# The first attention's entry: order of loads, two geometry staging buffers, order of projections, products and sines

**Trace summary.** How to read it: one execution, slowest core, us unless ns; L and a number is a source line. 1 busy time by engine, 2 the same in 40 slices (tenths; PEclk the granted TensorE clock), 3 DMA queues, 4 the chain that set the end, 5 groups by cost and what they waited for, 6 DMA issues and landing times.

```text
span 801.4 us, 15608 instructions
## 1 busy us (share of the span) xinstructions
PE 654.5 (82%) x4716; PEld 488.2 (61%) x4716; DVE 527.6 (66%) x1610; ACT 473.2 (59%) x1365; POOL 221.8 (28%) x324
## 2 busy tenths in 40 slices
PE   0565989999999999999789999988878878863761
PEld 0243767777778777878766776755554645543540
DVE  4543767777877777757756778767888788752220
ACT  2144777676777777665426778667866667630220
POOL 2311101111111110000335665222243354323354
PEclk9986999999999999999999999989999899865895
DMA  8312222222222222222108100000000000002222
GB/s 271 89 29 42 52 49 55 56 56 56 56 51 51 50 52 54 51 49 50 38 4 306 23 0 1 1 11 7 5 19 10 17 20 14 6 26 62 34 20 20
DMA packets 57121, 37.29 MB, mean 47 GB/s; under 512 B 6981, under 2 KB 54510, under 8 KB 56432
## 3 DMA queue, kind: packets, MB, share of 16 engines
q1 hardware_dynamic: 53744, 34.55, 18.1%
q0 software_dynamic: 3328, 2.13, 1.9%
HBM read 15.63 MB, written 5.32 MB: 26 GB/s over the span
## 4 chain that ended last, share of the span: by engine, by line
PE 45%; DVE 13%; SPq 12%; ACT 9%; issue 9%; DMA 7%; POOL 2%; DVEq 0%; ACTq 0%; POOLq 0%
SPq L1454 10%; PE D L1887 7%; PE S L634 4%; PE O L634 3%; PE O L1887 3%; ACT kZ L844 3%; DMA G<-Gc 3%; DMA out_dram<-pad 3%; PE A L1020 3%; ACT Gc L1586 3%; PE S L1020 3%; PE A L1887 2%; PE T L1937 2%; PE T L1063 2%; PE S L1887 2%
## 5 line engine op out<-in xcount | busy, mean ns | idle before, releaser
L1607 ACT ACTIVATE Pe<-S,nmx 128x128 f32<-128x128 f32 x256 | 74.1, 389 | 70.9 <-DVE nmx L1805 70.7
L844 ACT ACTIVATE kZ<-kZ,nmx 128x128 f32<-128x128 f32 x256 | 81.8, 395 | 57.3 <-DVE nmx L920 57.3
L1887 PE MATMUL D<-pad,Wblk 32*128 32x512 f32 x128 | 69.1, 661 | 14.7 <-ACT Gc L1586 14.5
L1887 PEld LDWEIGHTS O<-Vs,PT 128*128 128x128 f32 x512 | 66.6, 194 | 21.0 <-issue 14.8
L1887 PE MATMUL O<-Vs,PT 128*128 128x65 f32 x512 | 66.3, 273 | 11.4 <-DVE Os L1772 11.4
L1887 PE MATMUL T<-pad,Wblk 32*128 32x512 f32 x128 | 69.1, 661 | 0.0
L1529 POOL TENSOR_TENSOR rstd<-mv,epst 128x1 f32<-128x1 f32 x16 | 7.7, 480 | 206.3 <-DVE mv L1739 206.3
L781 POOL TENSOR_TENSOR pad<-rowM,hm_rel 128x512 f32<-128x512 f32 x32 | 33.2, 1057 | 91.4 <-ACT rowM L815 74.6
L1613 ACT COPY PT<-T 128x512 f32<-128x512 f32 x63 | 38.4, 609 | 29.9 <-PE T L1937 29.9
L1760 DVE TENSOR_TENSOR kZ<-A,bk 128x256 f32<-128x256 f32 x64 | 26.9, 421 | 42.6 <-ACT qS L1577 42.6
L1829 DVE SCALAR_TENSOR_TENSOR Pe<-G,Pe 128x512 f32<-128x512 f32 x64 | 44.1, 689 | 14.4 <-ACT Pe L1607 10.7
(11 more groups left out here) (243 smaller groups left out, 1770.0 us busy)
## 6 DMA issues: line engine op xcount, KB each, us to landing
G<-Gc SPq DMA_DIRECT2D x256, 64.0 KB
ctxS<-ctxT_dram SPq DMA_DIRECT2D x32, 64.0 KB, 2.3
slot_rows<-blank SPq DMA_DIRECT2D x1, 1048.0 KB, 7.6
pad<-slot_rows SPq DMA_DIRECT2D x8, 131.0 KB, 2.8
pad<-rel_bias_dram SPq DMA_DIRECT2D x1, 1024.0 KB, 4.7
pad<-mask_dram SPq DMA_DIRECT2D x1, 1024.0 KB, 6.9
G<-W_e_dram SPq DMA_DIRECT2D x1, 1024.0 KB, 8.9
G<-V_e_dram SPq DMA_DIRECT2D x1, 1024.0 KB, 12.3
```

Of the source, the lines that this page charges most:

```text
L844: last = nc.scalar.activation(P4[g][:, j, :], P4[g][:, j, :], ACT.Exp, bias=nmx[:, g % 2, j:j + 1])
L1607: last = nc.scalar.activation(Pe[g % 2][:, j, :], bS[g % 2][:, 128 * j:128 * j + 128], ACT.Exp, bias=nmx[:, g % 2, j:j + 1])
L1887: return M(o, l, r, start=start, stop=stop)
```

**Old kernel.**

| | before |
|---|---|
| time, median of three runs | 803.06 us |
| time of the profiled execution | 803.53 us |
| span of the profiled execution | 801.4 us |
| mean granted TensorE clock | 0.926 |
| TensorE matmul busy | 654.5 us (82%) |
| VectorE busy | 527.6 us (66%) |
| ScalarE busy | 473.2 us (59%) |
| GpSimd busy | 221.8 us (28%) |
| first spread of the geometry issued at | 51.20 us |
| first spread of batches 1, 2, 3, 4 issued at | 74.95, 96.34, 118.26, 140.38 us |
| chain of waits: share of the issuing of the spreads on the SP queue | 10% |

**Computes.**

```python
def _L0_xattn_ref(queries, keys, values, boxes, Wq, bq, Wk, bk, Wv, bv, Wo, bo, Wg, bg):
    emb = box_relational_embedding(boxes)        # log distances, times 100, sin and cos: 8 numbers for each pair
    g = relu(einsum('bnmd,hd->bhnm', emb, Wg) + bg[None, :, None, None])
    q = (queries @ Wq.T + bq)...                 # 16 heads of 64
    k = (keys @ Wk.T + bk)...
    v = (values @ Wv.T + bv)...
    a = einsum('bhqd,bhkd->bhqk', q, k) / sqrt(64)
    mn = softmax(log(clip(g, 1e-06, None)) + a, axis=-1)
    out = einsum('bhqk,bhkd->bqhd', mn, v).reshape(b, nq, H * D_V)
    return out @ Wo.T + bo
x = x + tanh(g_xattn[0]) * _L0_xattn_ref(_layernorm(x), ctx_1024, ctx_1024, boxes, ...)
x = x + tanh(g_ffn[0]) * _L0_ffn_ref(_layernorm(x), ...)       # nested attention
x = x + tanh(g_xattn[1]) * _L1_xattn_ref(_layernorm(x), ctx_1024, ctx_1024, mask, ...)
x = x + tanh(g_ffn[1]) * _L1_ffn_ref(_layernorm(x), ...)       # eight experts
```

**Change tried.** The SP queue loads in another order: boxes, then the first two batches of `X`, `bq`, `bk`, the first context, the three projection weights, `bv`, the three geometry constants, the second context, and after these the rest of `X`, `bo`, `WoT` and the later box rows. The 21 loads of the later stages' weights are issued behind the first spread. The staging tile is doubled: `Gcs[par]` is `Gc` or a free part of `pad`, with semaphores for each parity and half. In the entry, VectorE prepares the rows of batches 0 and 1 first and builds `Wblk` after the first angles; TensorE no longer waits for all weights, and puts each projection ahead of the geometry product of the same group; ScalarE evicts projections before products, takes the second sines at g = 3, and the logs of batches 2 and 3 after both. The angles of batch 2 and the later box rows move behind the first row maximum. The diff leaves out the renaming and moving of semaphores in the later stages.

```diff
--- before.py
+++ after.py
@@ -207,7 +207,7 @@
         s_V = sem("s_V"); s_Ve = sem("s_Ve"); s_st = sem("s_st"); s_mv = sem("s_mv"); s_var = sem("s_var")
         s_rstd = sem("s_rstd"); s_h = sem("s_h"); s_ctx = [sem("s_ctx0"), sem("s_ctx1")]
         s_rs = sem("s_rs")
-        s_gd = [sem("s_gd0"), sem("s_gd1")]
+        s_gd = [[sem(f"s_gd{i}{half}") for half in range(2)] for i in range(2)]
         s_x1 = sem("s_x1")
         s_out = sem("s_out")
 
@@ -218,6 +218,7 @@
                  for i in range(2)] for j in range(2))
         Ra = Eflat[:, 2048:2560].rearrange("p (c m) -> p c m", c=NC)
         E = [Eflat[:, 2560 + 1024 * i:3584 + 1024 * i].rearrange("p (f c m) -> p f c m", f=2, c=NC) for i in range(2)]
+        Gcs = [Gc[:], Eflat[:, 8192:10240].rearrange("p (r e) -> p r e", r=NR)]
         Kb = KR[:, 0, 0:512].rearrange("p (c m) -> p c m", c=NC)
 
...
@@ -1413,35 +1415,50 @@
 
         @block.sync
         def _(sp):
+            sp.dma_start(pn[:], A["box_pn"]).then_inc(s_ldb, 16)
+            sp.dma_start(kind[:], A["kind"]).then_inc(s_ldb, 16)
+
+            def box_part(part, s_part):
+                sp.dma_start(valM[:, part, :], A["box_row"][0][:, part, :]).then_inc(s_part, 16)
+                sp.dma_start(rowM[:, part, :], A["box_row"][1][:, part, :]).then_inc(s_part, 16)
+
+            box_part(slice(0, EARLY), s_ldb)
             sp.dma_start(ident[:], A["ident"]).then_inc(s_ld, 16)
             sp.dma_start(graw[:], A["gates"].partition_broadcast(128)).then_inc(s_ld, 16)
-            sp.dma_start(pn[:], A["box_pn"]).then_inc(s_ldb, 16)
-            sp.dma_start(kind[:], A["kind"]).then_inc(s_ldb, 16)
-
-            for part, s_part in ((slice(0, EARLY), s_ldb), (slice(EARLY, B), s_ldr)):
-                sp.dma_start(valM[:, part, :], A["box_row"][0][:, part, :]).then_inc(s_part, 16)
-                sp.dma_start(rowM[:, part, :], A["box_row"][1][:, part, :]).then_inc(s_part, 16)
-            sp.dma_start(X[:], A["x"].rearrange("b t d -> t b d")).then_inc(s_ldx, 16)
-            for dst, name in ((wrep, "wg"), (delta, "delta"), (bgp, "bg"), (WqT, "WqT"), (WkT, "WkT"), (WvT, "WvT"),
-                              (WoT, "WoT"), (bq, "bq"), (bk, "bk")):
-                sp.dma_start(dst[:], A[name]).then_inc(s_ldw, 16)
-            sp.dma_start(bvb[:], A["bv"].partition_broadcast(128)).then_inc(s_ldw, 16)
+            tokens = A["x"].rearrange("b t d -> t b d")
+            sp.dma_start(X[:, 0:2, :], tokens[:, 0:2, :]).then_inc(s_ldx, 16)
+            sp.dma_start(bq[:], A["bq"]).then_inc(s_ldx, 16)
+            sp.dma_start(bk[:], A["bk"]).then_inc(s_ldx, 16)
+
+            def first_ctx(n):
+                sp.dma_start(ctxS[n][:], A["ctxT"][:, n:n + 1, :].rearrange("d a t -> d (a t)")).then_inc(s_ctx[n], 16)
+
+            first_ctx(0)
+            for dst, name in ((WqT, "WqT"), (WkT, "WkT"), (WvT, "WvT")):
+                sp.dma_start(dst[:], A[name]).then_inc(s_ldq, 16)
+            sp.dma_start(bvb[:], A["bv"].partition_broadcast(128)).then_inc(s_ldq, 16)
+            for dst, name in ((wrep, "wg"), (delta, "delta"), (bgp, "bg")):
+                sp.dma_start(dst[:], A[name]).then_inc(s_ldg, 16)
+            first_ctx(1)
+            sp.dma_start(X[:, 2:B, :], tokens[:, 2:B, :]).then_inc(s_ldw, 16)
             sp.dma_start(bob[:], A["bo"].partition_broadcast(128)).then_inc(s_ldw, 16)
-
-            for st in (NEST, REL):
-                n = st.name
-                for dst, name in zip(st.W + [st.bq, st.bk, st.hm], ("Wq", "Wk", "Wv", "Wo", "bq", "bk", "hm")):
-                    sp.dma_start(dst[:], A[f"{name}_{n}"]).then_inc(st.s_w, 16)
-                for dst, name in ((st.bv, "bv"), (st.bo, "bo")):
-                    sp.dma_start(dst[:], A[f"{name}_{n}"].partition_broadcast(128)).then_inc(st.s_w, 16)
-            sp.dma_start(nwb[:], A["norm_wb"]).then_inc(NEST.s_w, 16)
-            sp.dma_start(wideT[:], A["wideT"]).then_inc(NEST.s_w, 16)
-            sp.dma_start(wide[:], A["wide"]).then_inc(NEST.s_w, 16)
+            sp.dma_start(WoT[:], A["WoT"]).then_inc(s_ldw, 16)
+            box_part(slice(EARLY, B), s_ldr)
+
+            def later_weights():
+                for st in (NEST, REL):
+                    n = st.name
+                    for dst, name in zip(st.W + [st.bq, st.bk, st.hm], ("Wq", "Wk", "Wv", "Wo", "bq", "bk", "hm")):
+                        sp.dma_start(dst[:], A[f"{name}_{n}"]).then_inc(st.s_w, 16)
+                    for dst, name in ((st.bv, "bv"), (st.bo, "bo")):
+                        sp.dma_start(dst[:], A[f"{name}_{n}"].partition_broadcast(128)).then_inc(st.s_w, 16)
+                sp.dma_start(nwb[:], A["norm_wb"]).then_inc(NEST.s_w, 16)
+                sp.dma_start(wideT[:], A["wideT"]).then_inc(NEST.s_w, 16)
+                sp.dma_start(wide[:], A["wide"]).then_inc(NEST.s_w, 16)
 
             def load_ctx(n, par, known):
 
-                if known is None or known >= 2:
-                    wait(sp, s_V, vjob(n - 3, 3) + 1)
+                wait(sp, s_V, vjob(n - 3, 3) + 1)
                 sp.dma_start(ctxS[par][:], A["ctxT"][:, bass.ds(n, 1) if not isinstance(n, int) else slice(n, n + 1), :]
                              .rearrange("d a t -> d (a t)")).then_inc(s_ctx[par], 16)
 
@@ -1451,14 +1468,13 @@
 
                 wait(sp, s_P, (b1 - 1) * 4)
                 for h in range(NH):
-                    sp.dma_start(G[par][:, h, :], Gc[NQ * h:NQ * h + NQ].rearrange("n r e -> n (r e)")).then_inc(s_gd[h // 8], 16)
-
-            load_ctx(0, 0, 0)
-            load_ctx(1, 1, 1)
+                    sp.dma_start(G[par][:, h, :], Gcs[par][NQ * h:NQ * h + NQ].rearrange("n r e -> n (r e)")).then_inc(s_gd[par][h // 8], 16)
 
             def body(b, par, known, it):
 
                 spread(b, par, known)
+                if known == 0:
+                    later_weights()
                 if known is None or known + 2 <= LAST:
                     load_ctx(b + 2, par, None if known is None else known + 2)
             over_batches(sp, body)
@@ -1466,6 +1482,9 @@
 
             sp.wait_ge(s_x1, B)
             sp.wait_ge(s_G, 2 * B)
+            for i in range(2):
+                for half in range(2):
+                    sp.wait_ge(s_gd[i][half], B // 2 * GD)
             sp.dma_start(bias1, A["rel_bias"]).then_inc(REL.s_w, 16)
             sp.dma_start(mrow.bitcast(I32), A["mask"].partition_broadcast(128)).then_inc(REL.s_w, 16)
 
@@ -1568,7 +1587,8 @@
                 wait(act, s_G, (n - 1) * 2)
                 nc.scalar.activation(E[par][:, 0], R[par], ACT.Sin, scale=SHARP)
                 nc.scalar.activation(E[par][:, 1], Ra, ACT.Sin, bias=quarter[:], scale=-SHARP).then_inc(s_sin, 1)
-                nc.scalar.preload_act_table_set("natural_log_exp_and_others")
+                if not isinstance(n, int) or n > 0:
+                    nc.scalar.preload_act_table_set("natural_log_exp_and_others")
 
             def evict_qk(b1, par, g):
                 act.wait_ge(s_qk, b1 * 4 + (g + 1))
@@ -1578,25 +1598,27 @@
                                                 bias=bq[:, t:t + 1], scale=DK ** -0.5)
                 last.then_inc(s_qke, 1)
 
-            def evict_g(b1, r):
+            def evict_g(b1, par, r, it):
                 act.wait_ge(s_G, b1 * 2 + (r // 2 + 1))
-                if r == 0 and (not isinstance(b1, int) or b1 > 0):
-                    for i in range(2):
-                        wait(act, s_gd[i], b1 * GD)
-                nc.scalar.activation(Gc[:, r, :], (bG, bY1)[r % 2][:, :], ACT.Identity, bias=bgp[:]).then_inc(s_Ge, 1)
+                if r == 0 and (not isinstance(b1, int) or b1 > 1):
+                    for half in range(2):
+                        wait(act, s_gd[par][half], it * GD)
+                nc.scalar.activation(Gcs[par][:, r, :], (bG, bY1)[r % 2][:, :], ACT.Identity, bias=bgp[:]).then_inc(s_Ge, 1)
 
             logs(0, 0)
             logs(1, 1)
             sines(0, 0)
             act.wait_ge(s_wb, 1)
+            act.wait_ge(s_ldg, 48)
             for g in range(4):
-                evict_g(0, g)
+                if g == 3:
+                    sines(1, 1)
                 evict_qk(0, 0, g)
-                if g == 1:
-                    sines(1, 1)
-                    logs(2, 0)
-                elif g == 2:
-                    logs(3, 1)
+                if g < 2:
+                    evict_g(0, 0, 2 * g, 0)
+                    evict_g(0, 0, 2 * g + 1, 0)
+            logs(2, 0)
+            logs(3, 1)
 
             def body(b, par, known, it):
                 for g in range(4):
@@ -1613,8 +1635,8 @@
                         nc.scalar.copy(PT[(g - 1) % 2][:].rearrange("p j q -> p (j q)"),
                                        bP[:, :]).then_inc(s_Te, 1)
                     if g < 2 and (known is None or known < LAST):
-                        evict_g(b + 1, 2 * g)
-                        evict_g(b + 1, 2 * g + 1)
+                        evict_g(b + 1, 1 - par, 2 * g, it + par)
```

(114 more changed lines are left out.)

**Effect.** The changed kernel took 780.89 us, median of four runs (769.72 to 787.52), against 806.23 us for the kernel before, median of four (803.02 to 813.38). What is said of the first attention is not touched by that: from 55 to 340 us it had the full granted clock, and the stretch from its last spread to its end took 44.24 us against 44.16 before.

The account below looks back on a forecast made before the run. The prediction took the kernel to be bound, where the change acts, by its entry and then by one staging buffer. It summed 803 - 26 (first transposition earlier) - 1 (second buffer) to 776 us, range 768 to 788.

Parts of the forecast that it names:

- The loads in order of need: Entry: the first sines, not the weights, gate the first geometry product, at about 21.5 us.
- The way from the first product to the first spread: Entry: product steps, evictions and one projection take about 12 us; first spread near 33.5 instead of 51.20, about 17.5 earlier.
- The first transposition of the first batch: TensorE, batch 0: comes near 46 instead of 72.02, about 26 us earlier.
- The 11.00 us stall of TensorE: TensorE idle before 68.31, as the second geometry eviction waits for the first spread to land; forecast to be gone.
- The second spread: Behind the 21 later weight loads, some 10 us of issuing: starts near 57.5, just in time.
- The mis-sized term: After the entry, with TensorE the limit: a second buffer recovers a little of the rest, 1 to 3 us in sum.
- The sum: Whole kernel: 803 - 26 - 1 gives 776 us; the first spread's lead was put at about 17.5 us.
- the 27 of the forecast: The gain taken off in the sum 803 - 26 - 1: 26 at the first transposition, 1 for the second buffer.
- The rival: Lower clock for busier TensorE, 0.79 over ten batches: loses about 57 us, gives 833 us; slower by over 1% 0.02.

**Why the prediction was right, and which of its terms was mis-sized.**

The kernel became faster by 25 us (806.23 to 780.89); 776 us had been forecast, within 768 to 788. A spread below is the 16 DMAs that copy the staging tile of one batch into `G`. The main cause is the second staging buffer. Put alone into the kernel before, it ended the first attention 20.3 us earlier (419.36 to 399.10) and brought the time from 805.73 to 786.10 us. Taken out of the changed kernel, it ended it 18.2 us later (388.66 to 406.83), with a time of 791.25 us. The entry, with its order of loads and of work, gave the other 10.4 to 12.5 of the 30.7 us by which the first attention ends earlier. Such marks, from one trace of each kernel, differ by up to 2.1 us where the program is the same; that is less than the distance between the two parts.

- The loads in order of need. The forecast said that the sines instead of the weights would gate the first geometry product, at about 21.5 us. It came at 21.63, where it had been 29.17. The late loads were only part of the old delay: VectorE waited no more than 0.39 us for the last of them before it built `Wblk`, had spent the time before on the later batches' box rows (1.81 and 1.02 us), and normalized the tokens only afterwards. What its new order gives by itself was not measured. With the old order of loads put back, the first attention ended 7.2 us later, since TensorE waited 9.34 us for the first context.
- The way from the first product to the first spread. The forecast was 12 us, with the spread at 33.5; measured were 10.5 us and 32.11. With the old order of TensorE and ScalarE put back, the spread came at 44.80 and the end 9.3 us later.
- The first transposition of the first batch, forecast near 46 and 26 us earlier, came at 47.90, 24.1 us earlier. The 11.00 us stall of TensorE before the second batch's geometry product did not vanish but shrank to 4.96 us: ScalarE takes the second batch's eviction behind the first exponentials, and these behind the row maximum and the logs of batch 3, for which it waited 4.73 us on VectorE.
- The second spread, behind the 21 weight loads, was forecast near 57.5 and "just in time". It came at 56.70, and no multiplication by `G` waited for a spread.
- The mis-sized term is what follows: "a second buffer recovers a little of the rest, 1 to 3 us in sum". Measured, the lead grows by 6.6 us behind the first transposition, from 24.1 to 30.7: to 25.9 at the fourth spread (118.26 against 92.36), 27.9 at the thirteenth (310.88 against 282.97), and 30.7 at the end. The middle batches, limited by TensorE in both kernels (38.34 and 38.62 of 40 us busy from 180 to 220 us), give 2.0 us over nine batches, about what was forecast for all. The ends of the loop give the other 4.6. In the last batches less other work is left, and the changed kernel issues its last two spreads 20.7 and 19.9 us after the one before. In the kernel before these steps were 22.2 and 20.8 us, and with each eviction of the changed kernel from batch 2 on waiting for the spread before it they were 21.4 and 22.5, as issuing, landing, evictions and product then stand in a row. Of the 13.4 us that these waits cost, 4 fell in the last three batches. With only the first such wait, in batch 1, the kernel lost 5.0 us, and that loss did not grow up to the last spread.
- The sum credited 17.5 of 26 us to the entry, as the lead at the first spread. That lead is real (19.1 us), but the entry alone does not keep it: with one buffer the first spread was 21.2 us early (29.97 against 51.20), and the end only 12.5. The freed buffer protects the lead. The waits on the one buffer came back in the next batches, and TensorE worked at half clock from 65 to 75 us (0.50 and 0.53), where the changed kernel had 1.00; what brought that clock on is not shown.
- What the forecast did not have: the part behind the first attention took 8.9 us longer in the profiled execution (390.9 us against 382.0, granted clock 0.87 against 0.89). In the kernel before and the six that were built to test parts of the change, whose program there is the same, it took 379.4 to 385.7 us, so no cause in the change is shown for it. So part of the nearness of the total is luck: the first attention gained 30.7 us instead of the 27 of the forecast, and later stages that the forecast left unchanged took some of it back.
- The rival, that busier TensorE would be granted a lower clock (833 us), fell: from 62 to 100 us the clock rose from 0.79 to 1.00, and it was 1.00 over the whole stretch from 55 to 340 us. The 0.79 of the kernel before followed a stall: TensorE did nothing from 60 to 65 us, and the granted clock was 0.50 and 0.56 in the 10 us behind.

**What to carry to other kernels.**

A single staging buffer costs its full round trip. In the kernel before, between its second and third spread, that was 13.0 us of issuing 16 transfers, 2.5 us until the last had landed, and 5.9 us of evictions and product, 21.4 us in all, where the changed kernel's middle batches take 21.1. Compare that sum with the length of an iteration where iterations are shortest, that is at the loop's start and end, and not only in its middle, where it may just fit. And compare kernels whose later stages scatter by 10 us by marks in the trace at the end of the changed stage, since the median of a few runs cannot tell 5 us. Use more than one mark: a loss of 5.0 us read 7.8 at the last mark alone, because the clock was lower in the 47 us before it.

**What the runs showed of the hardware.**

An idle TensorE came back at half clock. After no work from 40 to 45 us the changed kernel with one staging buffer had a granted clock of 0.50 (1.2 GHz) from 45 to 50 us, and with the waits put back from batch 2 on it had 0.50 in both windows from 70 to 80 us, behind a gap in its work. In the changed kernel, too, the first pause of 4.96 us was followed by a clock of 0.50 from 45 to 50 us. The Trainium skill, "TensorE: Matmul & The Clock Gate", section "HAM oscillation — how this bites in real kernels", describes such a loop, where a wait for a DMA lets the array fall back and the next work starts slow; these traces agree.

The last of the 16 transfers of batch 0's spread took 3.31 us from the start of its issue to landing in the kernel before, for 64 KB between two places of the on-chip memory:

```profile
63.58 3.31 DMA G<-Gc
```

Counted from the end of its issue, at 64.19, it was 2.7 us, so a sum of the 13 us of issuing and 3.3 counts about 0.6 us twice. The Trainium skill, "DMA: Bandwidth & Descriptors", section "Anatomy of one DMA", gives a fixed part of about 2.0 us and 436 GB/s for another issuing path; by its formula it would be an estimated 2.2 us. The measured 3.3 us decides here, at the end of 16 transfers issued in a row. Issuing such a transfer occupied the queue for 0.8 us each, where most of the plain loads took 0.43.

The granted clock does not tell all at the very start. The changed kernel's first geometry products of batch 0 step by 0.85 us from 22.62 to 24.32 us, and those from 29.75 us on by 0.43, while the granted clock reads 1.00 from the start to 25 us and from 25 to 35. The step of the same matmul is the safer measure there.
